# Key tiles of an attention unit summed in half-precision parts, on one core

## The chip, the core and the metric

The kernel runs on one core of a Trainium2 chip. The metric is device time in microseconds (us) for one execution. Its engines are named as in the profile: PE is TensorE's matmuls and PEld its weight loads, DVE is VectorE, ACT is ScalarE, POOL is GpSimd, SP is SyncE, which here issues all DMAs.

## What is computed

Two sequences of 4096 tokens of width 256 go through an attention without softmax and a feed-forward network in 4-bit steps, each with a residual and a layer norm:

```python
q, k = l2(heads(norm(x) @ w_q)), l2(heads(norm(x) @ w_k)); v = heads(x @ w_v)   # 16 heads of 16
resonance = 0.5 + 0.5 * tanh((q @ k.T - 0.27) * 15.0)          # for each head, 4096 x 4096
gate_q = 0.25 + 0.75 * sigmoid(q @ g_q); gate_k = 0.25 + 0.75 * sigmoid(k @ g_k)
fused = (resonance * gate_q[:, None] * gate_k[None, :]) @ v
x = layernorm(x + fused @ w_o + b_o)
gate, y = fp4(x) @ fp4(w_gate).T, fp4(x) @ fp4(w_up).T         # width 704
x = layernorm(x + fp4(silu(gate) * y) @ fp4(w_down).T)
```

`fp4` rounds blocks of 16 numbers to a grid of 4-bit values with a scale of their own. The tanh is computed as a sigmoid of twice the argument.

## The kernel before

The first stage goes through 16 blocks of 512 tokens and writes queries and keys to DRAM in two half-precision parts each, and the values, multiplied by their gate, in full precision.

The second stage, nearly all of the time, is 64 units. A unit is one block of 512 queries with four of the 16 heads (`HG`): `u = 4 * j + g`, j the block, g the heads. A unit goes through 32 key tiles of 128 keys, so 128 pairs of a key tile and a head. They are taken in 44 groups of alternately four and two (`GROUPS`; the last four have two each). For each group TensorE makes the scores (`scores`, L1266, half precision, 64 rows) in PSUM, and ScalarE makes their sigmoid (L714) into `res`, in full precision. TensorE's program is a loop over the groups n: wait for the sigmoid of group n (`b_act`), issue the scores of group n + 2 (two regions of PSUM), then the sums that a table `SUMS` puts at n, then a piece of feed-forward work if one stands at n. A sum (`sums`, L1276) multiplies a key tile's values (`vt`) with its sigmoids, for the four heads side by side in 32 columns each, and adds to one bank of PSUM. `res` holds four pairs of groups.

At the end of a unit VectorE multiplies the sums with the query gates (`end_unit`, L990) and signals `b_ev`. SP waits for it and then issues, in this order: four stores of the unit's sums to `fused_t`, four loads of gates, the load of `m_x`, the load of `m_f` (after all stores have landed), the loads of the next unit's keys, queries and values.

Units 4 to 63 each carry a tile of 128 tokens of the block before through projection and feed-forward, in pieces between the groups: P (projection of `m_f`), X (transposes of the quantized row), G0 to G3 (quarters of gate and up), and in the next unit H0, H1 (transposes) and D0, D1 (down). `BEGIN` and `END` say after which group's scores each stands. They share one bank of PSUM, and VectorE's work stands between them in a fixed order: `end_transposes` (after H0, H1), `begin_tile` (after P: residual, layer norm, quantizing), `end_tile` (after D1: residual, layer norm of the output), `gates` (copy after X, then the products after G0 to G3, then the quantizing of 704 numbers), `end_unit`. ScalarE makes the sigmoids of G0 and G1 at the groups of `GATE_ACT` (L724).

Four last tiles are done behind the units, in a stage of their own.

Of the kernel before, what the change touches and what calls it, by code (L numbers as in the profile page):

```python
# [23 lines left out]
HG = 4  # L24
# [36 lines left out]
NIN = 2 * 2 * len(PAIRS) + 1  # L61
# [3 lines left out]

SUMS = {
# [6 lines left out]
def sums_at(g):  # L73
    return SUMS.get(g, [])
# [6 lines left out]
assert [k for g in sorted(SUMS) for k in SUMS[g]] == list(range(KT))  # L81
assert all(last_group(KEY * HG + HG - 1) <= g <= last_group(KEY * HG) + 5 for g in SUMS for KEY in SUMS[g])
# [8 lines left out]
LAST_SIG, LAST_HI = 3, 4  # L91
# [1379 lines left out]
```

## Time and profile before

| | us |
|---|---|
| median of 3 runs | 4317.87 (4312.33 to 4320.58) |
| span of the profiled execution | 4317.8 |
| ScalarE busy in it | 4003.5 (93%) |
| TensorE's matmuls busy | 4135.3 (96%) |
| VectorE busy | 1561.2 (36%) |
| POOL busy | 159.5 (4%) |

The span is that of one execution, from its first instruction to its last. A busy TensorE is not one at its peak, since the ends of overlapping matmuls are modelled; so the table names no bottleneck by itself, and a unit has to be looked into.

### The profile page before, as it was taken

Reading aid. Unit: us, or ns where it says so; the run is one execution under the profiler, and the core shown is the slowest. Engines: PE = TensorE matmul, PEld = TensorE weight load, DVE = VectorE, ACT = ScalarE, POOL = GpSimd, SP = SyncE. Lnnn points to the kernel's source line nnn. Section 1 sums busy time; section 2 is a strip of 40 time slices with the busy share of each in tenths; the row PEclk is TensorE's granted clock in tenths of the full one; section 3 lists DMA queues with packets and bytes.
Section 4 is the critical chain, followed back from the end, with each engine's and each line's share of the span. In section 5 each row is a group of like instructions: output and inputs, shape, how many; then the busy total and the mean of one; then the engine's idle time right before and its main releaser. Section 6 shows DMA issues by size and latency. Waiting matters only on the chain.

```text
span 4317.8 us, 69385 instructions
## 1 busy us (share of the span) xinstructions
PE 4135.3 (96%) x28776; PEld 1273.5 (29%) x28776; DVE 1561.2 (36%) x4540; ACT 4003.5 (93%) x3271; POOL 159.5 (4%) x120
## 2 busy tenths in 40 slices
PE   7988899999999999999999999999999999999997
PEld 5651222222222222222222222222222222222223
DVE  6764023333333333333333333333333333333336
ACT  4669999999999999999999999999999999999993
POOL 2330000000000000000000000000000000000001
PEclk9999999999999999999999999999999999999998
DMA  3454443444334543444344434553354334443450
GB/s 108 126 138 79 71 67 65 65 79 79 58 62 78 79 62 60 75 79 67 64 67 79 76 56 65 79 79 58 61 79 79 59 61 77 79 62 59 77 83 13
DMA packets 179871, 313.70 MB, mean 73 GB/s; under 512 B 65264, under 2 KB 141808, under 8 KB 154608
## 3 DMA queue, kind: packets, MB, share of 16 engines
q1 hardware_dynamic: 179568, 309.41, 42.5%
q8 instruction: 221, 3.62, 0.4%
q14 instruction: 82, 0.67, 0.1%
HBM read 266.82 MB, written 42.47 MB: 72 GB/s over the span
## 4 chain that ended last, share of the span: by engine, by line
PE 71%; ACT 19%; DVE 4%; issue 3%; DMA 2%; SPq 1%; POOL 0%; DVEq 0%; POOLq 0%; ACTq 0%
PE ps L1276 35%; PE ps L1266 20%; ACT room L714 19%; PE ps L1303 8%; PE ps L1326 4%; PE ps L1288 1%; DMA m_f<-fused_t 1%; DVE room L866 1%; PE ps L1294 1%; PE ps L1221 0%; DVE st L820 0%; SPq L539 0%; DVE xnT L856 0%; SPq L515 0%; PE ps L1232 0%
## 5 line engine op out<-in xcount | busy, mean ns | idle before, releaser
L714 ACT ACTIVATE room<-ps 128x1024 f32<-128x1024 f32 (+1 forms) x2816 | 3755.6, 1416 | 127.3 <-PE ps L1266 116.4
L1276 PE MATMUL ps<-room,vt 128*32 128x512 f32 x16384 | 2077.8, 602 | 0.0
L1266 PE MATMUL ps<-qs,room 64*128 64x512 f16 x8198 | 1314.2, 383 | 114.3 <-ACT room L714 99.9
L1266 PEld LDWEIGHTS ps<-qs,room 64*128 64x128 f16 x8198 | 302.1, 93 | 1769.8 <-ACT room L714 1295.1
L1276 PEld LDWEIGHTS ps<-room,vt 128*32 128x32 f32 x16384 | 374.9, 108 | 868.7 <-issue 867.6
L1303 PE MATMUL ps<-wguT,m_xqT 128*128 128x352 f32 x960 | 348.2, 485 | 0.0
L975 DVE TENSOR_TENSOR vz<-ps,vz 128x352 f32<-128x352 f32 x120 | 63.0, 525 | 692.9 <-ACT vz L724 692.9
L980 DVE TENSOR_TENSOR vz<-ps,vz 128x352 f32<-128x352 f32 x120 | 63.0, 525 | 604.4 <-PE ps L1303 604.4
L1326 PE MATMUL ps<-wdnT,wqk 128*128 128x256 f32 x720 | 198.9, 404 | 0.6 <-DVE wqk L945 0.6
L1303 PEld LDWEIGHTS ps<-wguT,m_xqT 128*128 128x128 f32 x960 | 162.6, 189 | 105.2 <-issue 54.3
L608 POOL TENSOR_TENSOR m_x<-m_x,bo 128x256 f32<-128x256 f32 x60 | 43.9, 732 | 3812.3 <-DMA m_x<-in_L_attn_x_dram 3812.3
L962 DVE TENSOR_TENSOR m_x<-ps,m_x 128x256 f32<-128x256 f32 x60 | 25.5, 425 | 347.1 <-PE ps L1288 347.1
L1326 PEld LDWEIGHTS ps<-wdnT,wqk 128*128 128x128 f32 x720 | 121.8, 188 | 56.8 <-issue 46.6
L990 DVE TENSOR_TENSOR fs<-ps,gqb 128x512 f32<-128x512 f32 x64 | 44.3, 692 | 252.8 <-PE ps L1276 252.8
L1213 PE MATMUL ps<-wqk,xnT 128*128 128x512 f32 x256 | 125.2, 612 | 6.4 <-DVE xnT L856 6.4
L951 DVE TENSOR_TENSOR wv<-ps,m_x 128x256 f32<-128x256 f32 x60 | 25.5, 425 | 243.3 <-PE ps L1326 243.3
L676 ACT COPY room<-ps 128x512 f32<-128x512 f32 x64 | 37.4, 585 | 74.8 <-PE ps L1221 40.5
L944 DVE COPY wqk<-ps 128x128 f32<-128x128 f32 x60 | 17.5, 292 | 176.8 <-PE ps L1317 176.8
L1288 PE MATMUL ps<-wo,m_f 128*128 128x256 f32 x240 | 67.8, 405 | 6.8 <-DMA m_f<-fused_t 6.7
L1221 PE MATMUL ps<-wv,xT 128*128 128x256 f32 x256 | 72.0, 404 | 0.0
L970 DVE COPY m_xqT<-ps 128x256 f32<-128x256 f32 x60 | 25.5, 425 | 112.0 <-PE ps L1294 112.0
L600 POOL TENSOR_TENSOR room<-room 128x2048 f16<-128x2048 f32 x16 | 65.3, 4083 | 2.1 <-ACT room L655 1.9
(172 smaller groups left out, 2233.6 us busy)
## 6 DMA issues: line engine op xcount, KB each, us to landing
room<-k_parts SPq DMA_DIRECT2D x520, 256.0 KB, 9.4
vt<-v_gated SPq DMA_DIRECT2D x65, 1024.0 KB, 17.8
qs<-q_parts SPq DMA_DIRECT2D x520, 32.0 KB, 10.3
gqb<-q_gates SPq DMA_DIRECT2D x256, 64.0 KB, 2.1
room<-in_L_attn_x_dram SPq DMA_DIRECT2D x16, 512.0 KB, 4.1
v_gated<-vz SPq DMA_DIRECT2D x64, 128.0 KB, 2.2
fused_t<-fs SPq DMA_DIRECT2D x256, 32.0 KB, 1.7
q_parts<-room SPq DMA_DIRECT2D x30, 256.0 KB, 2.5
```

What stands on the lines that cost most here:

```text
L600: pool.tensor_tensor(part[1], qk[par][:, :, :], part[0], ALU.subtract).then_inc(a_lo, 1)
L714: act.activation(res[:, c, o:o + m, :], ps[:, o:o + m, :], ACT.Sigmoid, scale=2 * SHARP / QK_UP ** 2, bias=-2 * SHARP * THRESH).then_inc(b ...
L975: dve.tensor_tensor(m_tg[:, cols], ps[:, C_BANK, 0:FH], m_sg[:, cols], ALU.mult)\
L980: dve.tensor_tensor(m_hb[:, cols], ps[:, C_BANK, 0:FH], m_tg[:, cols], ALU.mult)\
L990: dve.tensor_tensor(fs[:, :], ps[:, SUM_BANK, :], gqb[:, :], ALU.mult).then_inc(b_ev, 1)
L1213: pe.matmul(ps[:, 4 + t % 2, :], xnT[:, c, tok], wqk[:, c, :], start=c == 0, stop=c == DC - 1)
L1221: ins = pe.matmul(ps[:, 6, 0:D], xT[:, c, tok], wv[:, c, :], start=c == 0, stop=c == DC - 1)
L1266: ins = pe.matmul(ps[:, BANK[n % 2] + i, :], ks[o:o + HROWS, par, h // 2, kt * P:(kt + 1) * P], qs[o:o + HROWS, par, h // 2, :], start=Tru ...
L1276: ins = pe.matmul(ps[32 * h:32 * h + 32, SUM_BANK, :], vt[:, par, n * HD:n * HD + 32], r, start=kt == 0, stop=kt == KT - 1, skip_group_che ...
L1288: ins = pe.matmul(c_ps[:, 0:D], m_f[:, c, :], wo[:, c, :], start=c == 0, stop=c == DC - 1)
L1303: ins = pe.matmul(c_ps[:, 0:FH], m_xqT[:, c, :], wguT[:, c, p * FH:(p + 1) * FH], start=c == 0, stop=c == DC - 1)
L1326: ins = pe.matmul(c_ps[:, 0:D], m_hqT[0:w, j, :], wdnT[0:w, j, :], start=j == 0, stop=j == FT_FULL)
```

## The change

In units 4 to 63 seven of the 32 key tiles, at positions 9, 12, ... 27, are summed from half-precision parts. VectorE copies the sigmoids of such a tile (four heads, 128x2048) to half precision (`r_hi`) and subtracts the copy (`r_lo`); TensorE multiplies both with the values' two half-precision parts, side by side in 32 columns (`vht`). So a head's sums come in two halves: the store of a unit has eight DMAs for four, `m_f` is loaded in two, and POOL adds them (`l_fa`) before P. The first stage makes the values' parts: a copy on ScalarE (`values_high`), a subtraction on POOL, a store. `KEY` orders the key tiles so that the seven tiles are the first of their blocks.

The other key tiles can be summed in halves of 256 queries (`LEFT`, `RIGHT`), and the tables are new: `SUMS_FIRST` for units 0 to 3, `SUMS` for the others, `BEGIN`, `END`, `GATE_ACT`, and `EARLY`, the groups at which a piece stands ahead of the sums. VectorE's functions are cut into smaller ones, and `CONVERT` says behind which of them a tile is converted. The weights of an ordinary sum are 16 columns instead of 32. In the diff the positions of the sums stand for one line of the table.

```diff
+LEFT, RIGHT, ALL, PARTS = slice(0, BLK // 2), slice(BLK // 2, BLK), slice(0, BLK), None
+CONV = (9, 12, 15, 18, 21, 24, 27)
...
 SUMS = {
...
+    16: [(9, PARTS), (10, RIGHT), (11, RIGHT)], 18: [(10, LEFT), (11, LEFT), (13, LEFT)], 20: [(13, RIGHT), (14, ALL)], 21: [(12, PARTS)],
...
+CONVERT = {"grid_x": (9,), "add_h": (12,), "turn_x": (15,), "gate0": (18,), "gate1": (21,), "gate2": (24,), "gate3": (27,)}
...
-BEGIN = {7: "P", 19: "X", 23: "G0", 27: "G1", 31: "G2", 35: "G3"}
-END = {0: "H0", 3: "H1", 11: "D0", 15: "D1"}
-GATE_ACT = {25: 0, 29: 1}
+BEGIN = {5: "P", 17: "X", 19: "G0", 25: "G1", 31: "G2", 34: "G3"}
+END = {0: "H0", 1: "H1", 8: "D0", 12: "D1"}
+GATE_ACT = {22: 0, 27: 1}
+EARLY = (0, 8, 12, 17, 31, 34)
...
-                    sp.dma_start(fd[b, (g * HG + h) * HD:(g * HG + h + 1) * HD, bass.ds(i * BLK, BLK)],
-                                 fs[32 * h:32 * h + HD, :]).then_inc(b_st, 16)
+                    for e in range(2):
+                        sp.dma_start(fd[b, e, (g * HG + h) * HD:(g * HG + h + 1) * HD, bass.ds(i * BLK, BLK)],
+                                     fs[32 * h + HD * e:32 * h + HD * (e + 1), :]).then_inc(b_st, 16)
...
-                    load_sums(m_f[:, :, :], j - 1, g).then_inc(l_f, 16)
+                    load_sums(m_f[:, :, :], j - 1, g, 0).then_inc(l_f, 16)
+                    load_sums(m_f2, j - 1, g, 1).then_inc(l_f, 16)
...
+                    pool.wait_ge(l_f, 32 * (k + 1))
+                    pool.tensor_tensor(m_f[:, :, :], m_f[:, :, :], m_f2, ALU.add).then_inc(l_fa, 1)
...
+            def convert(u, at):
+
+                c = parts_before(u) + CONV.index(at)
+                g, q = u % HG, last_group(at * HG)
+                r = res[:, (NGRP // 2 * g + q // 2) % RES_CYCS, 0:HG, :]
+                dve.wait_ge(b_act, u * NGRP + q + 1)
+                wait(dve, b_hv, c - 1)
+                dve.tensor_copy(r_hi[:, c % 2], r).then_inc(b_hi, 1)
+                dve.wait_ge(b_hi, c + 1)
+                dve.tensor_tensor(r_lo[c % 2], r, r_hi[:, c % 2], ALU.subtract).then_inc(b_lo, 1)
+
...
                 if ends(j, g):
-                    end_transposes(u - HG - 1)
+                    turn_h(e)
                 if begins(j, g):
-                    begin_tile(u - HG, g % 2)
+                    convert_after(u, "turn_h")
+                    add_x(b, g % 2)
+                    convert_after(u, "add_x")
+                    normed = norm_x1(b, g % 2)
+                    convert_after(u, "norm_x1")
+                    grid_x(b, g % 2, normed)
+                    convert_after(u, "grid_x")
                 if ends(j, g):
-                    end_tile(u - HG - 1, (g - 1) % 2)
+                    add_h(e, e % 2)
                 if begins(j, g):
-                    gates(u - HG)
+                    convert_after(u, "add_h")
+                if ends(j, g):
+                    norm_out(e, e % 2)
+                if begins(j, g):
+                    convert_after(u, "norm_out")
+                    turn_x(b)
+                    convert_after(u, "turn_x")
+                    for p in range(4):
+                        gate_part(b, p)
+                        convert_after(u, f"gate{p}")
+                    grid_h(b)
+                    convert_after(u, "grid_h")
                 if isinstance(j, int) and j == 0:
+                    if g == 1:
+                        dve.memset(m_hq[:, F:], 0.0)
...
-            def sums(kt, par, g):
+            def sums(at, cols, par, g):
 
                 for h in range(HG):
-                    n = kt * HG + h
+                    n = at * HG + h
                     q = max(i for i in range(NGRP) if FIRST[i] <= n)
-                    r = res[:, (NGRP // 2 * g + q // 2) % RES_CYCS, BANK[q % 2] + n - FIRST[q], :]
-                    ins = pe.matmul(ps[32 * h:32 * h + 32, SUM_BANK, :], vt[:, par, n * HD:n * HD + 32], r,
-                                    start=kt == 0, stop=kt == KT - 1, skip_group_check=True)
+                    r = res[:, (NGRP // 2 * g + q // 2) % RES_CYCS, BANK[q % 2] + n - FIRST[q], cols]
+                    if at == 0:
+                        v, w = v0[:, par, h, :], 2 * HD
+                    else:
+                        n = KEY[at] * HG + h
+                        v, w = vt[:, par, n * HD:(n + 1) * HD], HD
+                    ins = pe.matmul(ps[32 * h:32 * h + w, SUM_BANK, cols], v, r,
+                                    start=at == 0, stop=at == KT - 1, skip_group_check=True)
                 ins.then_inc(b_pv, 1)
 
+            def sums_of_parts(at, u, par):
+
+                i = CONV.index(at)
+                c = parts_before(u) + i
+                pe.wait_ge(b_lo, c + 1)
+                for part in (r_hi[:, c % 2], r_lo[c % 2]):
+                    for h in range(HG):
+                        ins = pe.matmul(ps[32 * h:32 * h + 32, SUM_BANK, :], vht[:, par, i, 2 * HD * h:2 * HD * (h + 1)],
+                                        part[:, h, :], start=False, stop=False, skip_group_check=True)
+                ins.then_inc(b_hv, 1)
+
             c_ps = ps[:, C_BANK, :]
...
-                    pe.wait_ge(l_f, 16 * (k + 1))
+                    pe.wait_ge(l_fa, k + 1)
...
+                    if n in EARLY:
+                        pieces(n, j, g)
+                    for at, cols in sums_at(u, n):
+                        if at == 0:
                             pe.wait_ge(b_ev, u + 1)
-                        sums(kt, par, g)
-                    if n in END and ends(j, g):
-                        end_piece(END[n], u - HG - 1)
-                    if n in BEGIN and begins(j, g):
-                        begin_piece(BEGIN[n], u - HG)
+                        if cols is PARTS:
+                            sums_of_parts(at, u, par)
+                        else:
+                            sums(at, cols, par, g)
+                    if n not in EARLY:
+                        pieces(n, j, g)
```

The first place is TensorE's projection P, early in a unit. In the kernel before it stands behind the scores of group 9 and waits for the load of `m_f` (`l_f`):

```order
L1266 MATMUL ps<-qs,room 128x512 [waits b_act]
L1266 MATMUL ps<-qs,room 128x512 x3
L1276 MATMUL ps<-room,vt 32x512 x4
L1266 MATMUL ps<-qs,room 128x512 [waits b_act]
L1266 MATMUL ps<-qs,room 128x512
L1288 MATMUL ps<-wo,m_f 128x256 [waits l_hT,l_f]
L1288 MATMUL ps<-wo,m_f 128x256
```

In the changed kernel it stands behind the scores of group 7 and waits for POOL's sum (`l_fa`); the half tile ahead of it (16x256) is one of the new ones:

```order
L1405 MATMUL ps<-qs,room 128x512 [waits b_act]
L1405 MATMUL ps<-qs,room 128x512 x3
L1420 MATMUL ps<-room,vt 16x256 x4
L1420 MATMUL ps<-room,vt 16x512 x4
L1405 MATMUL ps<-qs,room 128x512 [waits b_act]
L1405 MATMUL ps<-qs,room 128x512
L1443 MATMUL ps<-wo,m_f 128x256 [waits l_hT,l_fa]
L1443 MATMUL ps<-wo,m_f 128x256
```

P has moved two groups up, and its wait is for another engine. What stands ahead of that on SP, from the end of the unit before, was this in the kernel before:

```order
L515 DMA fused_t<-fs 16x512 [waits b_ev]
L515 DMA fused_t<-fs 16x512 x3
L539 DMA gqb<-q_gates 32x512 x4
L546 DMA m_x<-in_L_attn_x_dram 128x256 [waits l_r]
L521 DMA m_f<-fused_t 128x2x128 [waits b_st]
```

And in the changed kernel, where the second half of the sums goes to the space of `sm`:

```order
L592 DMA fused_t<-fs 16x512 [waits b_ev]
L592 DMA fused_t<-fs 16x512 x7
L616 DMA gqb<-q_gates 32x512 x4
L623 DMA m_x<-in_L_attn_x_dram 128x256 [waits l_r]
L598 DMA m_f<-fused_t 128x2x128 [waits b_st]
L598 DMA sm<-fused_t 128x2x128
```

Five more DMAs are issued before the load that P needs is on its way. The third place is VectorE between the quantizing of `m_xq` (last row L935) and the layer norm of the output (from L914), before:

```order
L935 TENSOR_TENSOR m_xq<-m_t,m_xs 128x256 [waits dve_step]
L951 TENSOR_TENSOR wv<-ps,m_x 128x256 [waits l_st1,l_D]
L914 BN_STATS m_lst<-wv 128x6 [waits l_fin]
L916 BN_AGGR m_lmv<-m_lst 128x2 [waits dve_step]
L918 TENSOR_SCALAR m_ln<-m_lmv 128x1 [waits dve_step]
```

And in the changed kernel (`r_lo` lies in the space of `xT` and `xnT` by turns):

```order
L1028 TENSOR_TENSOR m_xq<-m_t,m_xs 128x256 [waits dve_step]
L1037 CAST r_hi<-room 128x2048 [waits b_hv,b_act]
L1039 TENSOR_TENSOR xT<-room,r_hi 128x2048 [waits b_hi]
L1059 TENSOR_TENSOR wv<-ps,m_x 128x256 [waits l_st1,l_D]
L1037 CAST r_hi<-room 128x2048 [waits b_hv,b_act]
L1039 TENSOR_TENSOR xnT<-room,r_hi 128x2048 [waits b_hi]
L1007 BN_STATS m_lst<-wv 128x6 [waits l_fin]
```

The conversions of positions 9 and 12 now stand here, each behind a wait for ScalarE (`b_act`), and the layer norm and the copy after X (`turn_x`), for which TensorE's G0 waits, stand behind them.

## Rows read from the trace of the kernel before

**Rows 1.** The page: span, and busy time of each engine.
```profile
span 4317.8 us, 69385 instructions
...
PE 4135.3 (96%) x28776; PEld 1273.5 (29%) x28776; DVE 1561.2 (36%) x4540; ACT 4003.5 (93%) x3271; POOL 159.5 (4%) x120
```

**Rows 2.** Groups by line and form: count, busy us, mean ns, idle before them.
```profile
L714 ACT ACTIVATE room<-ps 128x2048 f32<-128x2048 f32 x1280 | 2407.8, 1881 | 31.2 <-PE ps L1266 20.9 <-DMA k_parts<-room 2.3
L1276 PE MATMUL ps<-room,vt 128*32 128x512 f32 x16384 | 2077.8, 602 | 0.0
L714 ACT ACTIVATE room<-ps 128x1024 f32<-128x1024 f32 x1536 | 1558.0, 1028 | 96.1 <-PE ps L1266 95.5
```

**Rows 3.** Timeline of VectorE: two evictions that follow one another (64 in all).
```profile
2026.21 0.69 DVE L990 TENSOR_TENSOR fs<-ps,gqb 128x512 f32<-128x512 f32 x1 [2.39 <-PE ps L1276]
2087.33 0.69 DVE L990 TENSOR_TENSOR fs<-ps,gqb 128x512 f32<-128x512 f32 x1 [2.39 <-PE ps L1276]
```

**Rows 4.** Timeline of ScalarE, runs without a pause: start, us, line, count.
```profile
524.02 11.82 ACT L714 ACTIVATE room<-ps 128x1024 f32<-128x1024 f32 x9 [0.19 <-PE ps L1266]
...
2060.22 0.46 ACT L724 ACTIVATE vz<-ps 128x352 f32<-128x352 f32 x1
...
2082.25 12.74 ACT L714 ACTIVATE room<-ps 128x1024 f32<-128x1024 f32 x10 [0.24 <-PE ps L1266]
```

**Rows 5.** Timeline of one unit: TensorE's sums, scores, P, G0, and one sigmoid.
```profile
2034.46 1.07 PE L1276 MATMUL ps<-room,vt 128*32 128x512 f32 x8
...
2035.78 1.13 PE L1288 MATMUL ps<-wo,m_f 128*128 128x256 f32 x4
...
2036.91 0.60 PE L1266 MATMUL ps<-qs,room 64*128 64x512 f16 x4
...
2037.44 1.92 PE L1276 MATMUL ps<-room,vt 128*32 128x512 f32 x16
...
2042.94 0.94 PE L1266 MATMUL ps<-qs,room 64*128 64x512 f16 x6
...
2043.59 7.29 ACT L714 ACTIVATE room<-ps 128x2048 f32<-128x2048 f32 x5 [0.15 <-PE ps L1266]
...
2058.74 1.45 PE L1303 MATMUL ps<-wguT,m_xqT 128*128 128x352 f32 x4
```

**Rows 6.** Timeline of SP and POOL at a unit's start; landing of the loads of `m_f`.
```profile
2088.11 1.73 SPq L515 DMA_DIRECT2D fused_t<-fs  x4
...
2092.57 0.62 SPq L521 DMA_DIRECT2D m_f<-fused_t  x1
...
2094.67 0.73 POOL L608 TENSOR_TENSOR m_x<-m_x,bo 128x256 f32<-128x256 f32 x1 [60.92 <-DMA m_x<-in_L_attn_x_dram]
...
DMA to landing us min/median/max: 2.1/2.5/5.8
```

**Rows 7.** VectorE: timeline of a layer norm, the copy after X, a quantizing; two groups.
```profile
2048.55 0.42 DVE L951 TENSOR_TENSOR wv<-ps,m_x 128x256 f32<-128x256 f32 x1 [4.09 <-PE ps L1326]
...
2051.99 0.41 DVE L920 TENSOR_SCALAR wv<-wv,m_lmv,m_ln 128x256 f32<-128x256 f32 x1
...
2054.14 0.42 DVE L970 COPY m_xqT<-ps 128x256 f32<-128x256 f32 x1 [1.73 <-PE ps L1294]
...
4224.09 0.89 DVE L926 TENSOR_REDUCE q_s<-vz 128x44 f32<-128x704 f32 x1
...
4229.82 0.89 DVE L935 TENSOR_TENSOR xh<-q_t,q_s 128x704 f32<-128x704 f32 x1
...
L866 DVE TENSOR_TENSOR room<-room,sm 128x2048 f32<-128x2048 f32 x16 | 36.6, 2284 | 0.0
...
L931 DVE TENSOR_SCALAR q_e<-q_xn 128x704 int32<-128x704 int32 x60 | 31.7, 528 | 2.0
```

**Rows 8.** Two windows: us, busy time (count) of each engine, granted clock, DMA.
```profile
320.00:324.00 4.00, 0.86 (x10) 0.10 (x2) 0.00 (x0) 1.70 (x2) 3.89 (x1) 0.85 0.76 196
324.00:328.00 4.00, 3.09 (x14) 0.53 (x16) 0.00 (x0) 3.64 (x3) 0.00 (x0) 0.50 0.03 9
```

More of the change, by code:

```diff
@@ L60 @@
 assert sum(GROUPS) == KT * HG and NGRP % 4 == 0
-NIN = 2 * 2 * len(PAIRS) + 1
-SUMS = {
[3 rows of a table removed]
-}
-def sums_at(g):
-    return SUMS.get(g, [])
+NIN = 2 * 2 * len(PAIRS) + 3
+LEFT, RIGHT, ALL, PARTS = slice(0, BLK // 2), slice(BLK // 2, BLK), slice(0, BLK), None
+CONV = (9, 12, 15, 18, 21, 24, 27)
+NCONV = len(CONV)
+TURN = [4 * i for i in range(NCONV)]
+REST = [k for k in range(KT) if k not in TURN]
+KEY = [TURN[CONV.index(p)] if p in CONV else REST[p - sum(1 for c in CONV if c < p)] for p in range(KT)]
@@ L77, in last_group, with sums_at, sums_before @@
+def sums_at(u, g):
+    return (SUMS if u >= HG else SUMS_FIRST).get(g, [])
 def last_group(n):
     return max(g for g in range(NGRP) if FIRST[g] <= n)
-assert [k for g in sorted(SUMS) for k in SUMS[g]] == list(range(KT))
-assert all(last_group(KEY * HG + HG - 1) <= g <= last_group(KEY * HG) + 5 for g in SUMS for KEY in SUMS[g])
+def sums_before(u):
+    first, later = (sum(1 for g in s for _, q in s[g] if q is not PARTS) for s in (SUMS_FIRST, SUMS))
+    return min(u, HG) * first + max(u - HG, 0) * later
@@ new lines, in parts_before @@
+def parts_before(u):
+    return max(u - HG, 0) * NCONV
+for TABLE in (SUMS_FIRST, SUMS):
+    for POS in range(KT):
+        COLS = [(g, ALL if q is PARTS else q) for g in TABLE for k, q in TABLE[g] if k == POS]
+        assert sorted(i for _, q in COLS for i in range(q.start, q.stop)) == list(range(BLK))
+        assert all(last_group(POS * HG + HG - 1) <= g <= last_group(POS * HG) + 5 for g, _ in COLS)
+    assert TABLE[min(TABLE)][0] == (0, ALL) and TABLE[NGRP - 1][-1] == (KT - 1, ALL)
+assert [p for g in sorted(SUMS) for p, q in SUMS[g] if q is PARTS] == list(CONV)
@@ L362, in build, with v_parts @@
         block = ctx.enter_context(nc.Block())
+        def v_parts(par):
+            return [vh[:, par].rearrange("p (h e d) -> p e h d", e=2, d=HD)[:, e] for e in range(2)]
         def a_steps(fori, step):
@@ L1427, in c_step @@
                 if has(kp, 0, NTAIL):
-                    wait(pe, c_f[1 - q2], 16 * (kp // 2 + 1))
+                    wait(pe, c_f[1 - q2], 32 * (kp // 2 + 1))
                     wait(pe, c_r, kp)
-                    for c in range(DC):
-                        ins = pe.matmul(ps[:, 0, 0:D], ft[:, 1 - q2, c, :], wo[:, c, :], start=c == 0, stop=c == DC - 1)
+                    for e in range(2):
+                        for c in range(DC):
+                            ins = pe.matmul(ps[:, 0, 0:D], ft[:, 2 * (1 - q2) + e, c, :], wo[:, c, :],
+                                            start=c + e == 0, stop=c + e == DC)
                     ins.then_inc(c_P, 1)
```

178 lines of the change are left out of this document (127 added, 51 removed), and 3 rows, old and new, of the table SUMS.

## The prediction

> **What bounds the kernel now.** I read the page first. ScalarE and TensorE are both nearly full [rows 1], so neither share says which of them sets the pace, and the rest is read from one unit in the steady part. The groups by line [rows 2] give the two loads: sigmoids on ScalarE (L714), which take scores from PSUM, and on TensorE the full-precision sums (L1276). Units are marked by VectorE's eviction of the sums (L990): it starts at 2026.21 and at 2087.33 [rows 3], so a unit lasts 61.12 us; 60 of the 64 units carry the feed-forward of a tile, and all that follows is told per such unit.
>
> What would ScalarE need alone? Nine sigmoids without a pause, five of two heads and four of four, took 11.82 us [rows 4]; less the last one (1.03, [rows 2]) that is 2.70 us for a pair of groups, about 1.78 for four heads and 0.92 for two. Twenty pairs, four more groups of two heads and two gate sigmoids of about 0.5 [rows 4] make **58.7 us**. So the unit holds 2.4 us in which ScalarE waits, and that is the most that any relief of TensorE can bring: 60 x 2.4 = 144 us. TensorE runs scores only two groups ahead of the sigmoid that it waits for, so whatever holds TensorE for longer than the two sigmoids in hand stops ScalarE too. This is what the reader should keep in mind: a wait that TensorE takes on is paid by ScalarE, and ScalarE never gets it back.
>
> **The change, part by part.**
>
> *Sums.* One key tile shows 1.07 us and two show 1.92 [rows 5]: 0.85 per tile in full precision, two passes. In half-precision parts a tile is eight matmuls of one pass, 512 columns each, four side by side as now. The trace has no such matmul with 32 weight columns; the nearest are the scores (half precision, 512 columns, two side by side), of which four take 2037.44 - 2036.91 = 0.53 [rows 5], or about 0.25 for each round. Two rounds: 0.43 to 0.5. Seven tiles save 2.6 to 3.0 us. Half key tiles have half the columns; were they to cost as much as whole ones (the other end), the 20 halves would add 8.5 us. I take half, since matmuls of 256 columns follow one another at half the distance in the projection P (four in 1.13, [rows 5]). More places at which TensorE changes from scores to sums (27 for 23) cost about 0.2 each (1.07 - 0.85). Net: TensorE does about 2 us less per unit. This is worth at most the 2.4 us above.
>
> *The projection P.* It moves from group 7 to group 5 and waits for `l_fa`. Call B the end of the eviction of the unit before. Before, SP issued four stores in 1.73 us and the load of `m_f` at 2092.57, with B = 2087.33 + 0.69 = 2088.02: B + 4.55 [rows 3, 6]. Now eight stores stand ahead of it, + 1.73, a second load follows it, + 0.45, the load lands 2.5 us later [rows 6], and then POOL adds the two (128x256, 0.73 like its sum of `m_x`, [rows 6]). That makes B + 4.55 + 1.73 + 0.45 + 2.5 + 0.73 = B + 10.0. P takes 1.13, and a sigmoid starts 0.65 after four scores are issued (2042.94 to 2043.59, [rows 5]): group 8 can start at B + 11.8. ScalarE in the meantime has groups up to 7. In the trace group 0 ends 2.76 + 1.78 us after 2082.25 [rows 4], so at 2086.8, which is B - 1.2; groups 1 to 7 are 4 x 0.92 + 3 x 1.78 = 9.0, so ScalarE runs dry at B + 7.8. **Wait: 4.0 us.** Behind P stand all scores, so nothing hides it.
>
> *The end of the unit.* Conversion of position 27 waits for group 36; `grid_h` behind it took 4229.82 + 0.89 - 4224.09 = 6.6 us [rows 7], and the eviction stands behind that. From the end of group 36: conversion 3.6 (next part) + 6.6 + 0.7 = 10.9, while group 0 of the next unit ends after 6 x 0.92 + 2 x 1.78 = 9.1. So B moves from 1.2 to 1.8 us behind group 0, and the wait at P grows to **4.6**; the transposes of H0 and H1 slide by the same and cost some 0.5 more.
>
> *Conversions and G0.* Each is a copy of 2048 elements to half precision and a subtraction. The subtraction is like VectorE's product of two inputs of 2048 elements, 2284 ns [rows 7]. The copy isn't in the trace: from below, the one-input operation on 704 elements took 528 ns [rows 7], so 2048 take at most 1.5; from above, 2.3 as for two inputs. It is nearest to the first (one input, SBUF to SBUF), and with the fixed part counted once I take 1.3: 3.6 us together. Now the order: position 12 can be converted only when sigmoid group 16 has ended (call it A); behind it stand `norm_out` (from 2048.97 to 2052.40: 3.4) and `turn_x` (0.42) [rows 7], and for the latter TensorE's G0 waits, now after group 19. So G0 starts at A + 3.6 + 3.4 + 0.4 + 0.1 = A + 7.5, takes 1.4 (1.45 in [rows 5], with its drain), and group 22 can start 0.65 after it: A + 9.6. ScalarE has groups 17 to 21 in hand, 3 x 0.92 + 2 x 1.78 = 6.3. **Wait: 3.3 us.** Before, `turn_x` had no conversion ahead of it and was read four groups later.
>
> The Trainium skill ("VectorE: DVE Perf Modes", section "Mode 2×_2P — use both read ports for one tensor") says that a copy with one source, SBUF to SBUF, makes two results a cycle whatever its type, and that tensor_tensor cannot. The row of 528 ns beside that of 2284 agrees; by the page the copy is about 1.1 us (estimate), and the sum would be 0.2 us a conversion lower. At the other end, 2.3, each of the two waits grows by 1.0.
>
> *G1 and the gate sigmoid.* G1 now stands, after group 25, behind two scores (0.3) and the parts of position 15, a half tile and a whole one (0.45 + 0.43 + 0.85 and a change-over, 1.9). Its gate sigmoid comes after group 27 and can start 1.5 after G1 does, as 2060.22 follows 2058.74 [rows 4, 5]: 0.3 + 1.9 + 1.5 = 3.7 us after group 25, when groups 26 and 27 have taken 2.7. **1.0 us.** Other places where two sums and a piece meet (groups 31, 34) I put at 1.2, half of what such places cost now.
>
> *Clock.* While TensorE was busy for 0.86 of 4 us, the granted clock fell, to 0.50 (1.2 GHz) in the next 4 us, in which TensorE was busy again for 3.09 [rows 8]. At P it would stand still for some 4 us in each unit, at G0 for about 2.5. If the clock falls at P, P takes 1.1 longer and the scores behind it 0.4: **1.5 us**. I count it at P and not at G0. The Trainium skill ("TensorE: Matmul & The Clock Gate", section "HAM oscillation — how this bites in real kernels") describes just this: a wait for data between tiles lets the clock fall and the next tile starts slow. The trace agrees at that place; by it the change would lose again at each wait.
>
> *Hidden.* In the first stage, a copy on ScalarE (256 elements, about 0.46) and a subtraction on POOL (0.73) for each of 16 blocks, beside TensorE: 0 to 19 us, taken as 5. At the end four more stores and a second half of each load and projection: 0 to 10, taken as 5. The first four units have no conversions and gain from the half tiles, 0 to 4 x 2.4; taken as 4. The loads of `v0` and `vht` stand behind those of the next unit's keys and have the rest of the unit to land; I count nothing for them.
>
> **Sum.** 58.7 + 4.6 + 0.5 + 3.3 + 1.0 + 1.2 + 1.5 = 70.8 us instead of 61.1. 60 x 9.7 = 582; with 6 from the rest, 4317.8 + 588 = 4906 us, **4900**. The span of the profiled execution, 4317.8, is the median of the runs shown (4317.9) to 0.1, so nothing is added for it. A difference of 0.2% (9 us) is about what a measurement here can tell from none.
>
> **Rivals.**
> 1. *The waits are there, the clock holds.* Then 69.3 us, with the shortest landing (2.1, [rows 6]), a copy at half the time of the subtraction (1.1) and no loss at the small places 66.5: 4317.8 + 60 x 5.4 + 6 = 4650 to 4815. For it: in the steady part the page shows no fall of the clock.
> 2. *The copy runs at the rate of two inputs and the clock falls at both waits.* 70.8 + 2 x 1.0 + 1.9 = 74.7: 5140. For it: no copy of this form is in the trace.
> 3. *Faster: neither chain reaches ScalarE.* TensorE's relief then counts: about 59.3 us, 4317.8 - 60 x 1.8 = 4210. It needs `l_fa` at B + 6.0 (not 10.0) and a conversion in about 0.4 us (not 3.6), so that G0 is ready when group 21 ends. Each of the two is far from its rows; one alone still leaves over 3 us a unit.
> 4. *Half tiles cost as much as whole ones.* TensorE then gets 6 us more work a unit, partly inside the waits: some 3 us a unit more, about 5080.
>
> **Chances.** The forecast with both waits and a fall of the clock in many units, 4815 to 5100: 0.55. Rival 1: 0.25. Rival 2 or 4, above 5100: 0.08. Waits shorter than I find but over the gain, 4327 to 4650: 0.05. No change: 0.02. Rival 3: 0.05. A range from 4650 to 5100 holds 0.80. Slower 0.93, same 0.02, faster 0.05.
>
> **What would show it.** In the profile after: TensorE's P line waits for POOL, some 4 us in each of 60 units, and its G0 line for VectorE's copy of `m_xqT`, 2 to 3 us; idle time before sigmoids of over 500 us, against 127 in the groups of before [rows 2]; VectorE's copy to half precision at 1.1 to 1.5 us and its subtraction at 2.3; sums of parts at half the time of a tile; the granted clock under 1.00 in the steady part. The prediction is wrong if `m_f` and its second half are summed by B + 6, if TensorE reaches G0 so late for other reasons that VectorE is no longer the last, or if the copy and the subtraction together take under a microsecond.

## The result, and the profile after

The changed kernel takes 4932.20 us (median of four runs, 4920.09 to 4938.62), the kernel before 4316.72 beside it: 1.1423 times as long, 95% interval 1.1406 to 1.144. The forecast was 4900 within 4650 to 5100. The page of the profiled execution, and the groups of it that carry the story:

```profile
span 4929.5 us, 82343 instructions
...
PE 4216.9 (86%) x34360; PEld 1402.6 (28%) x34360; DVE 3004.1 (61%) x5322; ACT 4008.6 (81%) x3287; POOL 213.5 (4%) x196
...
L805 ACT ACTIVATE room<-ps 128x1024 f32<-128x1024 f32 (+1 forms) x2816 | 3755.8, 1421 | 677.9 <-PE ps L1405 651.2
...
L1037 DVE CAST r_hi<-room 128x2048 f16<-128x2048 f32 x420 | 514.3, 1225 | 372.4 <-ACT room L805 371.9
...
L1039 DVE TENSOR_TENSOR xnT<-room,r_hi 128x2048 f16<-128x2048 f32 x210 | 481.4, 2293 | 7.2
...
L1458 PE MATMUL ps<-wguT,m_xqT 128*128 128x352 f32 x960 | 357.1, 495 | 126.2 <-DVE m_xqT L1081 126.2
...
L1443 PE MATMUL ps<-wo,m_f 128*128 128x256 f32 x240 | 120.9, 657 | 226.8 <-POOL m_f L692 226.8
```

ScalarE's busy time is what it was (4003.5 in [rows 1]), and nothing works longer there. What grew is the idle time in front of its sigmoids, 677.9 us against 31.2 + 96.1 in [rows 2]: 551 of the 615 us of the result stand in this one field (677.9 - 127.3, and 4932.2 - 4316.7). Two of TensorE's lines name what held it. P (L1443) waited 226.8 us for POOL's sum of `m_f`, 3.8 us in each of 60 units, and G0 (in L1458) 126.2 us for the copy of `m_xqT`, 2.1 each.

The evictions, answering to [rows 3]: the fourth and the last of all, and two that follow one another.

```profile
555.98 0.69 DVE L1104 TENSOR_TENSOR fs<-ps,gqb 128x512 f32<-128x512 f32 x1 [58.29 <-PE ps L1420]
...
2195.49 0.69 DVE L1104 TENSOR_TENSOR fs<-ps,gqb 128x512 f32<-128x512 f32 x1
...
2267.14 0.69 DVE L1104 TENSOR_TENSOR fs<-ps,gqb 128x512 f32<-128x512 f32 x1
...
4844.30 0.69 DVE L1104 TENSOR_TENSOR fs<-ps,gqb 128x512 f32<-128x512 f32 x1
```

The unit shown lasts 71.65 us; over the 60 units with feed-forward the mean is (4844.30 - 555.98) / 60 = 71.47. The forecast was 70.8; in the kernel before the mean of the same 60 units is 61.24 (61.12 in the unit of [rows 3]). Now the timeline of the unit that begins at B = 2195.49 + 0.69 = 2196.18, first the place of P, then that of G0 (start, us, engine, line, and in brackets the idle time before it):

```profile
2196.27 3.75 SPq L592 DMA_DIRECT2D fused_t<-fs  x8
...
2200.07 1.81 SPq L616 DMA_DIRECT2D gqb<-q_gates  x4
...
2202.46 0.39 SPq L598 DMA_DIRECT2D m_f<-fused_t  x1
...
2202.90 0.46 SPq L598 DMA_DIRECT2D sm<-fused_t  x1
...
2205.28 0.72 POOL L692 TENSOR_TENSOR m_f<-m_f,sm 128x256 f32<-128x256 f32 x1 [0.57 <-DMA sm<-fused_t]
...
2206.06 2.07 PE L1443 MATMUL ps<-wo,m_f 128*128 128x256 f32 x4 [3.07 <-POOL m_f L692]
...
2209.14 2.79 ACT L805 ACTIVATE room<-ps 128x2048 f32<-128x2048 f32 x2 [4.95 <-PE ps L1405]
...
2222.42 1.23 DVE L1037 CAST r_hi<-room 128x2048 f16<-128x2048 f32 x1 [1.52 <-ACT room L805]
...
2229.20 0.42 DVE L1081 COPY m_xqT<-ps 128x256 f32<-128x256 f32 x1
...
2229.67 1.45 PE L1458 MATMUL ps<-wguT,m_xqT 128*128 128x352 f32 x4 [2.14 <-DVE m_xqT L1081]
...
2231.70 1.88 ACT L805 ACTIVATE room<-ps 128x2048 f32<-128x2048 f32 x1 [3.02 <-PE ps L1405]
```

P starts at B + 9.9, behind eight stores, four gate loads and three more loads on SP; ScalarE stands for 4.95 us. That is one of the shorter waits: over the 60 units P starts at B + 9.6 to B + 12.8, in the mean at B + 10.6, since the sum that it waits for comes late by as much. G0 starts 7.3 us after group 16 ended (at A = 2222.4), and ScalarE stands for 3.02. ScalarE stands longer than TensorE waits, since the held-up piece and the scores behind it have to be done first. Last, windows around P and around G2 (us; busy time of PE, PEld, DVE, ACT, POOL; granted clock; DMA):

```profile
2202.90:2206.00 3.10, 0.08 (x2) 0.00 (x0) 0.00 (x0) 1.29 (x2) 1.44 (x2) 0.90 1.01 229
2206.00:2210.00 4.00, 3.94 (x14) 1.61 (x18) 1.54 (x7) 0.86 (x1) 0.00 (x1) 0.50 1.03 118
2210.00:2214.00 4.00, 4.00 (x20) 1.29 (x12) 3.45 (x16) 3.56 (x3) 0.00 (x0) 0.72 1.10 122
2242.00:2246.00 4.00, 2.47 (x22) 0.34 (x15) 2.54 (x3) 4.00 (x3) 0.00 (x0) 1.00 0.00 0
2246.00:2250.00 4.00, 3.61 (x22) 0.68 (x22) 1.24 (x1) 3.13 (x3) 0.00 (x0) 0.57 0.02 4
```

After P's wait the granted clock is 0.50 (1.2 GHz) and P takes 2.07 us where it took 1.13 [rows 5]. The last two windows show a second fall, at G2, which the prediction did not have. By the trace's clock records the clock fell 117 times. In the 60 units it fell 59 times some 10 us after B (P), 16 times at 32 to 37 us (G0) and 32 times at 48 to 51 us (G2); before, it fell 7 times in all and never in these units.

### The profile page after: what moved, and what is told of

It is laid out like the page before. It is cut to its first block, busy times and chain, and to the rows that moved or that the text cites. A ratio compares the mean times of both kernels' runs of the same rounds, so it can differ in the third digit from the quotient of the medians.

```text
span 4929.5 us, 82343 instructions
## 1 busy us (share of the span) xinstructions
PE 4216.9 (86%) x34360; PEld 1402.6 (28%) x34360; DVE 3004.1 (61%) x5322; ACT 4008.6 (81%) x3287; POOL 213.5 (4%) x196
## 4 chain that ended last, share of the span: by engine, by line
ACT 32%; PE 27%; DVE 21%; SPq 7%; issue 7%; DMA 4%; POOL 1%; DVEq 0%; POOLq 0%; ACTq 0%
ACT room L805 31%; PE ps L1420 8%; PE ps L1405 8%; PE ps L1458 5%; SPq L592 4%; DMA sm<-fused_t 4%; DVE r_hi L1037 3%; PE ps L1443 2%; SPq L616 2%; PE ps L1431 1%; DVE xT L1039 1%; DVE xnT L1039 1%; DVE q_t L1026 1%; DVE q_t L1027 1%; DVE q_xn L1023 1%
## 5 line engine op out<-in xcount | busy, mean ns | idle before, releaser
L805 ACT ACTIVATE room<-ps 128x1024 f32<-128x1024 f32 (+1 forms) x2816 | 3755.8, 1421 | 677.9 <-PE ps L1405 651.2
L1420 PE MATMUL ps<-room,vt 128*16 128x256 f32 (+1 forms) x18080 | 1695.8, 484 | 1.9 <-issue 1.9
L1405 PE MATMUL ps<-qs,room 64*128 64x512 f16 x8198 | 1418.2, 401 | 301.0 <-ACT room L805 279.2
L1037 DVE CAST r_hi<-room 128x2048 f16<-128x2048 f32 x420 | 514.3, 1225 | 372.4 <-ACT room L805 371.9
L1420 PEld LDWEIGHTS ps<-room,vt 128*16 128x16 f32 x18080 | 407.6, 97 | 762.7 <-issue 565.9
L1039 DVE TENSOR_TENSOR xnT<-room,r_hi 128x2048 f16<-128x2048 f32 x210 | 481.4, 2293 | 7.2
L1039 DVE TENSOR_TENSOR xT<-room,r_hi 128x2048 f16<-128x2048 f32 x210 | 481.4, 2293 | 7.2
L1458 PE MATMUL ps<-wguT,m_xqT 128*128 128x352 f32 x960 | 357.1, 495 | 126.2 <-DVE m_xqT L1081 126.2
L1443 PE MATMUL ps<-wo,m_f 128*128 128x256 f32 x240 | 120.9, 657 | 226.8 <-POOL m_f L692 226.8
L1458 PEld LDWEIGHTS ps<-wguT,m_xqT 128*128 128x128 f32 x960 | 164.3, 191 | 285.6 <-DVE m_xqT L1081 143.7
L1431 PE MATMUL ps<-r_hi,vht 128*32 128x512 f16 x1680 | 167.8, 390 | 0.0
L1443 PEld LDWEIGHTS ps<-wo,m_f 128*128 128x128 f32 x240 | 67.9, 312 | 254.8 <-POOL m_f L692 244.6
L817 ACT ACTIVATE vz<-ps 128x352 f32<-128x352 f32 x120 | 55.3, 461 | 60.6 <-PE ps L1458 60.6
```

The lines of the kernel that those rows point to most:

```text
L805: act.activation(res[:, c, o:o + m, :], ps[:, o:o + m, :], ACT.Sigmoid, scale=2 * SHARP / QK_UP ** 2, bias=-2 * SHARP * THRESH).then_inc(b ...
L1037: dve.tensor_copy(r_hi[:, c % 2], r).then_inc(b_hi, 1)
L1039: dve.tensor_tensor(r_lo[c % 2], r, r_hi[:, c % 2], ALU.subtract).then_inc(b_lo, 1)
L1405: ins = pe.matmul(ps[:, BANK[n % 2] + i, :], ks[o:o + HROWS, par, h // 2, kt * P:(kt + 1) * P], qs[o:o + HROWS, par, h // 2, :], start=Tru ...
L1420: ins = pe.matmul(ps[32 * h:32 * h + w, SUM_BANK, cols], v, r, start=at == 0, stop=at == KT - 1, skip_group_check=True)
L1431: ins = pe.matmul(ps[32 * h:32 * h + 32, SUM_BANK, :], vht[:, par, i, 2 * HD * h:2 * HD * (h + 1)], part[:, h, :], start=False, stop=False ...
```

## The experiments

Two theories were set against one another. **Theory 1:** TensorE works its queue in order and runs only two groups ahead, so each wait or heap in the queue is paid by ScalarE; the loss lies in where P, G0 and the sums stand and in what they wait for. **Theory 2:** VectorE's added work, 7 x (1.225 + 2.293) = 24.6 us per unit, sets the pace. Unless told otherwise, an experiment edits the changed kernel, all 64 units run, and nothing is left out of the computation.

### The two waits, one at a time and together

*e1_load_first*: SP loads what P needs ahead of the stores and the gate loads, where it can. A unit with `g` > 0 needs only sums of the block before, long stored; the first unit of a block needs the stores just issued, and stays as it is.

```diff
+                if begins(j, g) and g > 0:
+                    load_tile()
                 if not first:
                     store_sums(j if g else j - 1, (g - 1) % HG)
...
-                    sp.wait_ge(b_st, 32 * HG * u)
+                    sp.wait_ge(b_st, 32 * HG * HG * j)
```

> In three of four units the tile's sums were stored units ago, so there SP issues the loads of m_x and m_f ahead of the unit's stores and gates; units of the first four heads keep the old order and are the comparison within the run. Theory 1 (each wait of TensorE is paid by ScalarE): P no longer waits in those units and the clock doesn't fall there; each loses about 5.2 us (4.95 + 0.44 of ScalarE's idle time at P less 0.2), 45 units, 234 us: about 4700 us; the units of the first four heads stay at some 71 us. Theory 2 (VectorE's added work of 25 us a unit sets the pace, and the waits are only where its lateness shows): the time comes back at G0, at the parts or at the eviction; over 4870 us.

*e2_turn_first*: VectorE copies X's result before the output's layer norm, not after it.

```diff
-                if ends(j, g):
-                    norm_out(e, e % 2)
                 if begins(j, g):
-                    convert_after(u, "norm_out")
                     turn_x(b)
...
                         gate_part(b, p)
+                        if p == 0 and ends(j, g):
+                            norm_out(e, e % 2)
```

> VectorE copies the transposed row (turn_x) right behind the conversion of position 12, and the layer norm of the output comes behind the product after G0. Theory 1: m_xqT is ready 4.1 us after sigmoid group 16, before TensorE reaches G0 (5.2 after it); ScalarE's wait there falls from 3.0 to about 0.9, 2.1 x 60 = 126 us: about 4805 us. Theory 2: the 3.4 us of layer norm only move behind G0 and delay the conversions of 18 and 21; less than 30 us.

*e3_both*: both edits.

> Both edits. Theory 1: the two waits are independent, so the gains add up, 234 + 126: about 4570 us. Theory 2: over 4800 us. If P's lateness had given VectorE the time that G0's chain needs, the sum would fall short of 360 by about that.

Measured: 4670.85, 4806.6 and 4520.34 us, one run each, beside 4316.75 for the kernel before. So the loads are worth 261 us (234 expected), the copy 126 (as expected), both 412 (360 expected, and 25 more than the two by themselves). The lines that waited, first of e1, then of e2:

```profile
L1462 PE MATMUL ps<-wguT,m_xqT 128*128 128x352 f32 x960 | 360.5, 499 | 126.6 <-DVE m_xqT L1085 126.6
...
L1447 PE MATMUL ps<-wo,m_f 128*128 128x256 f32 x240 | 79.7, 461 | 58.4 <-POOL m_f L696 58.4
```

```profile
L1457 PE MATMUL ps<-wguT,m_xqT 128*128 128x352 f32 x960 | 348.2, 485 | 0.0
...
L1442 PE MATMUL ps<-wo,m_f 128*128 128x256 f32 x240 | 119.6, 650 | 245.5 <-POOL m_f L692 245.5
```

Each edit takes away its own wait and not the other: with the loads moved, 226.8 falls to 58.4 at P (what is left belongs to the 15 units that begin a block) and G0 keeps its 126; with the copy moved, 126.2 falls to nothing at G0, and P's wait grows by 19. VectorE's work is the same in all three, so theory 2 fails here. The clock fell 107 times in the 60 units of the changed kernel, 47 times in e1's, 94 in e2's and 34 in e3's; that the gains beyond the expected ones are these falls wasn't tested by itself.

### No conversions

*e4_no_conversions*: the seven tiles are summed by TensorE from the full values, in the same places; VectorE converts nothing.

```diff
-CONVERT = {"grid_x": (9,), "add_h": (12,), "turn_x": (15,), ...
+CONVERT = {}
+SUMS = {g: [(p, ALL if q is PARTS else q) for p, q in s] for g, s in SUMS.items()}
```

> No conversions: the seven tiles are summed in full precision where their parts stood; order of sums and pieces, half tiles, eight stores and two loads stay. Theory 1: the wait at P stays (it is SP's), with its fall of the clock; G0 finds m_xqT ready (2.1 less), and the eviction is no longer behind VectorE (0.6 less); TensorE's 3 us more work lie partly in its waits: about 4780 us, 4700 to 4850. Theory 2: without VectorE's added work the time is near that of the kernel before, under 4400 us.

Measured: 4878.92 (one run), a gain of 53 us; theory 1's window was missed by 29. The wait of G0 is gone, since no conversion stands ahead of `turn_x` any more (the layer norm still does), but P waited 254.5 us, more than before the edit (its sum comes at B + 11.0 in the mean, not B + 10.6; why later isn't shown), and TensorE had 7 x 0.43 us more to do:

```profile
L1460 PE MATMUL ps<-wguT,m_xqT 128*128 128x352 f32 x960 | 348.1, 485 | 0.0
...
L1445 PE MATMUL ps<-wo,m_f 128*128 128x256 f32 x240 | 112.6, 618 | 254.5 <-POOL m_f L694 254.5
```

Theory 2, which asked for less than 4400, falls: without a single conversion the kernel is still 13% slower than the one before.

### The price of the clock by itself

*e8_filled_wait*: P's wait for `l_fa` stays, but TensorE does six idle products of 256 columns ahead of it, on the bank that P starts afresh.

```diff
                 if what == "P":
-                    pe.wait_ge(l_fa, k + 1)
                     wait(pe, l_hT, 2 * k)
+                    for i in range(6):
+                        pe.matmul(c_ps[:, 0:D], wo[:, 0, 0:P], wo[:, 1, :], start=True, stop=True)
+                    pe.wait_ge(l_fa, k + 1)
```

> The changed kernel, with six idle products of 256 columns (about 2.9 us at full clock) issued in front of P's wait for l_fa, on the bank that P starts afresh; the wait itself stays. If TensorE's lower clock after that wait is a cost of its own (1.5 us per unit in the prediction, 2 to 3.5 if it reaches into the groups behind): 71.5 falls to 68 to 70 us, 4730 to 4850. If the lower clock only goes along with the wait: 4932 within 20.

Measured: 4860.87 (one run), just outside the window; products whose result is thrown away made the kernel 71 us faster. Ten falls are left near P instead of 59 and 20 at G2 instead of 32, but 26 at G0 instead of 16. In 21 units the clock doesn't fall at all. The quickest of them, from 1751.93 to 1819.81, takes 67.88 us, with ScalarE's waits in it (place of P, of G0, the gate sigmoid, G2):

```profile
1762.27 1.13 PE L1445 MATMUL ps<-wo,m_f 128*128 128x256 f32 x4
...
1763.98 18.98 ACT L805 ACTIVATE room<-ps 128x2048 f32<-128x2048 f32 x14 [3.34 <-PE ps L1405]
1785.98 1.88 ACT L805 ACTIVATE room<-ps 128x2048 f32<-128x2048 f32 x1 [3.01 <-PE ps L1405]
...
1795.51 0.47 ACT L817 ACTIVATE vz<-ps 128x352 f32<-128x352 f32 x1 [1.01 <-PE ps L1460]
...
1804.97 15.10 ACT L805 ACTIVATE room<-ps 128x2048 f32<-128x2048 f32 x12 [0.76 <-PE ps L1405]
```

P still comes only at B + 9.65 and ScalarE still stands for 3.34 us, but P takes 1.13. Over the 21 units P starts at B + 9.64 to B + 11.75 and the unit lasts 67.88 to 69.98 us, always 58.2 us more than P's start: a later P is paid in full, as theory 1 has it. So a unit at full clock with the changed kernel's mean start, B + 10.6, would take 58.2 + 10.6 = 68.8 us (an estimate), and 71.47 - 68.8 = 2.7 us per unit, some 160 of the 615, is the clock's. The unit of 71.65 us shown above is 3.8 longer than this quickest one, but it has falls at both P and G2, and its P comes 0.2 later.

### The order of sums and pieces

*e5_spread_order*: both edits of e3; in the first unit of a block, the loads for P also go ahead of the gate loads; most pieces stand elsewhere, P, D0, D1, G0, G2 and G3 now ahead of their group's sums (`EARLY`), and the sums are dealt out so that a group with a piece carries little else. VectorE's order follows: the layer norm of the output goes behind the product after G1, and the conversions of 24 and 27 each go one place up.

```diff
-    16: [(9, PARTS), (10, RIGHT), (11, RIGHT)], 18: [(10, LEFT), (11, LEFT), (13, LEFT)], ...
-    23: [(16, RIGHT)], 25: [(15, PARTS), (16, LEFT), (17, ALL)], 27: [(20, ALL)], 29: [(18, PARTS)],
+    16: [(11, ALL)], 17: [(9, PARTS)], 18: [(10, LEFT), (10, RIGHT)], 19: [(12, PARTS)],
+    20: [(13, RIGHT)], 22: [(13, LEFT), (14, ALL), (15, PARTS)], 24: [(16, ALL)],
+    27: [(17, ALL), (20, ALL)], 28: [(18, PARTS), (19, ALL)], 31: [(22, RIGHT)],
...
-BEGIN = {5: "P", 17: "X", 19: "G0", 25: "G1", 31: "G2", 34: "G3"}
-END = {0: "H0", 1: "H1", 8: "D0", 12: "D1"}
+BEGIN = {7: "P", 18: "X", 20: "G0", 25: "G1", 30: "G2", 37: "G3"}
+END = {0: "H0", 2: "H1", 9: "D0", 15: "D1"}
```

> On top of the run that moves the loads and turn_x (4520 us: 62.8 us per unit away from the units that begin a block of queries, some 68 in those), P stands at group 7 instead of 5, D0 and D1 at 9 and 15, G0 at 20, G2 and G3 at 30 and 37, and the sums are dealt out so that no group carries a feed-forward piece and more than about one key tile; in the first unit of a block the two loads of l_f go ahead of the four gate loads. Theory 1 (ScalarE is late only because TensorE's own queue has a wait or a heap in it): ScalarE's own 59.2 us per unit becomes the pace, 62.8 falls to 59.2 to 60 and the block's first unit with it, so 4520 - 45 x 3 - 15 x 8.5 = about 4260, between 4220 and 4320, below the kernel before. Theory 2 (VectorE's seven conversions, 25 us of a unit, keep TensorE waiting whatever the order): not under 4470.

Measured: 4213.72 us, the median of 5 runs (4211.24 to 4214.38), beside 4315.79: 0.9764 times the kernel before, interval 0.9751 to 0.9777. It came out 6 us under the expected window and beats both kernels. The unit from 2103.92 to 2163.22, its evictions, ScalarE's timeline and the window:

```profile
2103.92 0.68 DVE L1104 TENSOR_TENSOR fs<-ps,gqb 128x512 f32<-128x512 f32 x1
2163.22 0.68 DVE L1104 TENSOR_TENSOR fs<-ps,gqb 128x512 f32<-128x512 f32 x1
```

```profile
2103.01 29.93 ACT L809 ACTIVATE room<-ps 128x1024 f32<-128x1024 f32 x22
2132.81 0.49 ACT L821 ACTIVATE vz<-ps 128x352 f32<-128x352 f32 x1
...
2153.91 6.46 ACT L809 ACTIVATE room<-ps 128x2048 f32<-128x2048 f32 x6 [0.36 <-PE ps L1405]
2160.54 4.58 ACT L809 ACTIVATE room<-ps 128x2048 f32<-128x2048 f32 x3 [0.17 <-PE ps L1405]
```

```profile
2103.92:2163.22 59.30, 57.51 (x488) 17.47 (x488) 44.21 (x75) 58.76 (x47) 1.46 (x2) 1.00 0.49 81
```

ScalarE is busy for 58.76 of 59.30 us, and goes 22 sigmoids without a pause where P stood; the clock is whole. VectorE converts as much as ever in this shorter unit, so the amount of its work didn't set the pace of the changed kernel. Idle time before the sigmoids:

```profile
L809 ACT ACTIVATE room<-ps 128x1024 f32<-128x1024 f32 (+1 forms) x2816 | 3717.2, 1425 | 63.7 <-PE ps L1405 60.2 <-DMA k_parts<-room 2.2
```

*e9_order_alone*: the same places and conversions, but the loads and the order of `turn_x` and `norm_out` as in the changed kernel.

> The spread order's places of sums and pieces on the changed kernel, with SP's loads of l_f behind the stores and gate loads as there, and norm_out ahead of turn_x as there. By theory 1 each wait stays its own: P two groups (2.7 us) later meets most of its wait for l_fa (3.1 us), but G0 is only one group later and still waits for turn_x at 7.3 us behind the end of group 16, some 1 to 3 us: 60.5 to 62.5 us per unit, 4290 to 4410, and up to 4470 if the clock falls there in many units. Rival (the order does all of it, the moved loads and turn_x nothing): 4215 to 4240.

Measured: 4527.24 (one run), a gain of 405 us, but over the window. Both waits are still there:

```profile
L1454 PE MATMUL ps<-wguT,m_xqT 128*128 128x352 f32 x960 | 364.8, 504 | 102.8 <-DVE m_xqT L1077 102.8
...
L1439 PE MATMUL ps<-wo,m_f 128*128 128x256 f32 x240 | 86.0, 491 | 136.8 <-POOL m_f L692 136.8
```

I had P's wait mostly met by two groups; 136.8 / 60 = 2.3 us of it are left per unit, and with them 48 falls of the clock in the 60 units. TensorE comes to P at B + 8.5 instead of B + 6.8, 1.7 us later and not 2.7, and the sum that P waits for comes at B + 10.8 in the mean, while I had gone by a unit in which it came before B + 9.9. The quickest units take 62.3 us, as expected, the mean is 64.7. Order alone (405) and moved loads and copy alone (412) are worth 719 together in e5, 98 less than their sum, though e5 has an earlier load in a block's first unit besides. A later P and an earlier load shorten the same wait: P's 226.8 us fall by 90 through the order and by 168 through the loads.

### What the parts and the halves are worth once there is room

*e6_spread_no_conversions*: e5 without conversions, with `ALL` for `PARTS` in the same places. *e7_no_conversions_own_order*: likewise, but with sums and pieces dealt out for whole-value sums (P at 6, G0 at 18, G1 at 23, G2 at 31, G3 at 36).

> The spread order with the conversions left out: the same places, but the seven tiles are summed from the full values by TensorE, at some 0.43 us more each, 3.0 us per unit. If the half-precision parts are worth their 25 us of VectorE once the order has room (theory 1): slower than the spread order with them by up to 3 us per unit, 20 to 190 us, some 4350. If the parts are worth nothing or cost: the same as the spread order or faster.

> As the run before, but the sums and pieces dealt out for whole-value sums throughout (P at 6, G0 at 18, G1 at 23, G2 at 31, G3 at 36): without conversions VectorE's chain is short. Theory 1: TensorE's 3 us more are partly hidden, 60 to 60.5 us per unit, about 4270 to 4320, below or at the kernel before; then the parts are worth 0.5 to 1 us per unit only. Theory 2 (the conversions are the loss): as fast as the spread order with them or faster by 20 us or more.

Measured: 4351.49 (one run), and 4316.54 (median of ten runs, 1.0003 times the kernel before, interval 0.9994 to 1.0012), both as theory 1 had it. So the parts, which looked like the loss in e4, are worth 138 us where the rest stays, and 103 us against the best order without them that I tried, as much as e5 gains on the kernel before. Of the 103, some 66 are in the 45 units that don't begin a block (60.76 us each against 59.30). The other 37 are in the 15 that do; there P stands one group earlier in e7 and waits 21.0 us in all (10.6 in e5), so a later place for it might win part of that back. This wasn't run. Idle time before the sigmoids, e6 and then e7, beside the 63.7 us in e5:

```profile
L808 ACT ACTIVATE room<-ps 128x1024 f32<-128x1024 f32 (+1 forms) x2816 | 3763.0, 1426 | 159.2 <-PE ps L1397 148.3 <-DMA k_parts<-room 2.3
```

```profile
L807 ACT ACTIVATE room<-ps 128x1024 f32<-128x1024 f32 (+1 forms) x2816 | 3760.8, 1416 | 125.0 <-PE ps L1396 105.0 <-DMA k_parts<-room 2.3
```

*e10_spread_whole_tiles*: e5 with each of the eight tiles in halves summed in one piece, in the later half's group, as in `-34: [(22, LEFT), (25, ALL)]`, `+34: [(22, ALL), (25, ALL)]`.

> The spread order with no halves: each of the eight tiles in two halves is summed in one piece, in the later half's group. If halves only cost (a second start for each): 5 to 15 us faster than the spread order, under 4213. If they are worth something as the small change that fits beside a piece: groups 14, 22 and 34 get a heap of 0.4 us more than ScalarE's group leaves, 0.5 to 1.5 us per unit, 4240 to 4310.

Measured: 4302.78 (one run), within the window of halves that are worth something: 89 us slower than e5, 1.5 us per unit, with 142.3 us idle before the sigmoids:

```profile
L807 ACT ACTIVATE room<-ps 128x1024 f32<-128x1024 f32 (+1 forms) x2816 | 3740.0, 1440 | 142.3 <-PE ps L1403 139.6 <-DMA k_parts<-room 2.4
```

In this order halves are worth having as the small piece that fits beside a feed-forward piece. How much of the 89 us a new order for whole tiles would win back wasn't tried.

## Why the prediction was right, step by step

The sign, the two waits and their causes were as forecast, and the time lies within 0.7% of 4900. That the unit came within 0.7 us of the forecast (71.47 against 70.8) is in part luck: the waits at full clock were put 0.5 us too high (69.3 against the 68.8 worked out under e8) and the clock 1.2 us too low (1.5 against 2.7). The terms of the sum, with what they measured at full clock (the quickest unit of e8 without a fall, P at B + 9.65) and in the changed kernel (the unit from 2196.18, P at B + 9.9):

| term of the sum | forecast, us | full clock | changed kernel |
|---|---|---|---|
| ScalarE alone | 58.7 | 59.3 | 59.6 |
| wait at P | 4.6 | 3.3 | 4.95 + 0.44 |
| H0 and H1 | 0.5 | 0.15 | 0.15 |
| wait at G0 | 3.3 | 3.0 | 3.0 |
| G1's gate sigmoid | 1.0 | 1.0 | 1.0 |
| other places | 1.2 | 0.8 | 2.1 |
| shorter gaps | none | 0.4 | 0.4 |
| clock | 1.5, at P | 0 | within the rows above |
| unit | 70.8 | 67.9 | 71.65 |

- *The projection P*: `l_fa` was set at B + 10.0 by the sum; P started at B + 9.9 in the unit shown, each link of the chain (stores, gate loads, two loads, landing, POOL) near its row, and at B + 10.6 in the mean. That the chain ends at a time that differs by up to 3 us between units was not in the forecast. In the quickest unit at full clock ScalarE's wait was 3.3, not 4.6. The slide of 0.6 at the end of the unit that I had added did not come: ScalarE ran dry at B + 8.0, where the sum with the slide has B + 7.2. The rest is that unit's early load.
- *Conversions and G0*: copy 1.225 us (1.3 forecast, between 1.1 and 2.3), subtraction 2.293 (2.3), G0 at A + 7.3 (7.5). A tile of parts took two rounds, 0.44 (0.43 to 0.5). Rival 2, which needed 2.3 for the copy, is out. By the Trainium skill ("VectorE: DVE Perf Modes", section "Mode 2×_2P — use both read ports for one tensor") the copy was put at 1.1 us, an estimate; the trace's 1.225 lies 0.1 us above it and agrees.
- *Clock*: the step that was mis-sized. I counted 1.5 us at P and nothing elsewhere; it fell at P in 59 of the 60 units, but also at G0 in 16 and at G2 in 32, and cost 2.7 per unit in the mean. In the unit shown ScalarE stood 2.05 longer at P (4.95 + 0.44 - 3.34), of which 0.2 is P's later start, and 1.4 longer at G2 (2.1 - 0.76). Without the falls the kernel would have taken some 4932 - 60 x 2.7 = 4770 us, in rival 1's range.
- *Other places (groups 31, 34)*: 1.2 forecast; 0.76 at full clock, 2.1 with the fall that began there.
- *Half tiles*: rival 4 is out. One tile and a half took 1.48 us where a whole one took 1.06 (below), so a half costs half.
- *TensorE's work*: seven tiles of parts save 7 x (0.85 - 0.44) = 2.9 us a unit; the lower end of 2.6 in the prediction should read 2.45 by its own terms. The places at which sums stand are 25 for 24, not 27 for 23. Neither enters the sum.
- *Hidden*: the rest of the program was put at 6 us more. Outside the 60 units it took 4929.5 - 60 x 71.47 = 641 us, before 4317.8 - 60 x 61.24 = 643, so nothing was lost there.
- *Faster (rival 3)*: its 59.3 us and 4210 are what e5 reached, 59.30 and 4213.7. The judgement that this kernel didn't meet its condition was right, but the condition itself was not the right one. In e3 `l_fa` came at B + 4.4 in 45 units and G0 waited for nothing, and those units still took 62.8 us and more; 59.3 needed the new order of sums and pieces too. And a conversion didn't have to shrink to 0.4 us: e5 has it at 3.5, with the copy for G0 no longer behind the layer norm.

TensorE's sums in the changed kernel, a whole tile, then a tile and a half:

```profile
2196.70 1.06 PE L1420 MATMUL ps<-room,v 128*32 128x512 f32 x8
...
2199.07 1.48 PE L1420 MATMUL ps<-room,vt 128*16 128x512 f32 x16
```

## What to carry to other kernels

When an engine works its queue in order a little ahead of the one that sets the pace, read a change not by how much work it saves there but by the first instruction in that queue that has to wait, and by what stands ahead of the producer on its own queue; here some 7.6 of 10.2 us per unit were such waits and their like (68.8 against 61.2), and the rest the clock that falls behind them. Judge an idea only after its waits are gone: the half-precision parts seemed worthless in a bad order (leaving them out gained 53 us) and were worth 138 us in a good one (e6 against e5). Halves of a job are worth their overhead where they fill the room beside a piece that can't be cut.

## What the runs showed of the hardware

The granted clock fell without a long wait: between 2242 and 2246 TensorE was busy for 2.47 of 4 us, in short stretches with no idle time over 0.83 us between them, at a clock of 1.00, and the granted clock was 0.57 in the next 4 us. This cost 1.4 us in the unit shown, and a fall came at this place in 32 units. The two longest idle times there:

```profile
2243.70 0.61 PE L1405 MATMUL ps<-qs,room 64*128 64x512 f16 x4 [0.78 <-ACT room L805]
...
2246.39 1.04 PE L1405 MATMUL ps<-qs,room 64*128 64x512 f16 x4 [0.83 <-ACT room L805]
```

The Trainium skill ("TensorE: Matmul & The Clock Gate", section "A second HAM failure mode: psum-queue depth-cycling") describes that short idle times between groups of matmuls are enough; the trace agrees at this place. Work that computes nothing held the clock up: with six idle products ahead of P's wait, the falls near P went from 59 to 10, and the kernel got 71 us faster. A fall avoided at P went with more falls at the next place: of e8's 50 units without one at P 25 had one at G0, of its ten with one a single one. But at G2 e8 has 20 falls for 32, and e1, which moves only the loads for P, has 8; why the clock falls at a later place in some units and not in others stays open. Filling G0's wait likewise wasn't tried: its bank is being read by VectorE at that time.
